# Router logits with the weights stationary: three routers of a four-layer model computed the other way round

## What was changed

The router's weights become the stationary operand (32 or 8 columns) and 512 tokens move: 2 halves x 2 x 3 = 12 products, into banks 5 and 6, as experts by tokens. ScalarE copies each half to a new tile LF, and eight plain fp32 transposes turn LF back, tile by tile, into bank 7, where the rest of the router finds the logits as it did. ScalarE makes these copies ahead of the router's own activation (Exp or Sigmoid).

```diff
+        LF = A.take("LF", [E, T])
...
             if f.router:
+                for h in range(2):
+                    act.wait_ge(s.lf, h + 1)
+                    nc.scalar.activation(LF[:, h * HALF:(h + 1) * HALF], c.PS[0:E, 5 + h, :], ACT.Copy).then_inc(s.lfd, 1)
                 f.router_scalar(act, nc, c, s, RW=RW, RWH=RWH, EX=EX, SC=SC, PR=PR, E=E, n_small=n_small)
...
             if f.router:
                 pe.wait_ge(s.lsub, 1)
+                for h in range(2):
+                    mm3(nc, c.PS[0:E, 5 + h, :], RWH, RWL, c.XTH, c.XTL,
+                        [((slice(None), k, slice(None)), (slice(None), k, slice(h * HALF, (h + 1) * HALF)))
+                         for k in range(KT)]).then_inc(s.lf, 1)
                 for t in range(NT):
-                    mm = mm3(nc, c.PS[:, 7, t * E:(t + 1) * E], c.XTH, c.XTL, RWH, RWL,
-                             [(x, (slice(None), k, slice(None))) for k, x in enumerate(xt_tile(t))])
+                    if t % 4 == 0:
+                        pe.wait_ge(s.lfd, t // 4 + 1)
+                    mm = nc.tensor.transpose(c.PS[:, 7, t * E:(t + 1) * E], LF[:, t * P:(t + 1) * P], c.ident[0:E, 0:E])
                 mm.then_inc(s.lg, 1)
```

More of the change, by code:

```diff
@@ L797 @@
 FFN_SEMS = ("raw0 raw1 deq wh wl gu sig h hh hl down acc xres "
-            "lg lmax lsub lexp lsum lrec lpr ltop ltops lrep lsel gsum grec gate fold foldw lora small sentinel")
+            "lg lmax lsub lexp lsum lrec lpr ltop ltops lrep lsel gsum grec gate fold foldw lora small sentinel lf lfd")
 def ffn(nc, c, A, name, f):
```

## What the kernel has to compute

```python
# second layer (32 experts, 6 chosen)
weights = jax.nn.softmax(flat @ Wr, axis=-1)             # flat: (1024, 256), Wr: (256, 32)
top_w, top_idx = jax.lax.top_k(weights, TOP_K)
...
# third layer (8 experts, 2 chosen)
router_logits = xf @ gate_weight.T + xf @ gate_delta.T   # gate_delta = 2 * lora_B @ lora_A
probs = jax.nn.softmax(router_logits.astype(jnp.float32), axis=-1)
...
# fourth layer (8 experts, 2 chosen)
logits = jnp.einsum('td,ed->te', X, gate_w)
scores = jax.nn.sigmoid(logits)
```

## The kernel as it stood

| what | value |
|---|---|
| median of 3 runs | 2713.25 us (2712.65 to 2714.1) |
| the profiled execution's own time | 2717.09 us |
| span of the profiled execution | 2715.3 us |
| TensorE busy | 2497.8 us (92% of the span) |
| VectorE / ScalarE busy | 1741.4 us (64%) / 1309.3 us (48%) |
| granted clock, mean of the span | 0.961 |
| router of layer 2, 1704.7 to 1715.2 us | TensorE busy 10.32 of 10.50 us, granted clock 0.50 |
| router of layer 3, 2172.7 to 2183.2 us | TensorE busy 10.37 of 10.50 us, granted clock 0.50 |
| router of layer 4, 2525.8 to 2534.3 us | TensorE busy 8.40 of 8.50 us, granted clock 0.62 |

### One profiled run, no edit

How to read it: one execution, slowest core, us unless ns; L and a number is a source line. 1 busy time by engine, 2 the same in 40 slices (tenths; PEclk the granted TensorE clock), 3 DMA queues, 4 the chain that set the end, 5 groups by cost and what they waited for, 6 DMA issues and landing times. The chain is left out here.

```text
span 2715.3 us, 48100 instructions
## 1 busy us (share of the span) xinstructions
PE 2497.8 (92%) x17004; PEld 2002.9 (74%) x17004; DVE 1741.4 (64%) x3450; ACT 1309.3 (48%) x2700; POOL 478.1 (18%) x638
## 2 busy tenths in 40 slices
PE   6999999999999898999999997999978897999898
PEld 5978889788898776666666665888877686666676
DVE  6666566675666566666666665666665456777676
ACT  3554545545455435556555554333344132777333
POOL 2011010110101013122222210122222023220111
PEclk9999999999999898999999999899989688999899
DMA  2000000000000001011000000111110100100111
GB/s 61 17 4 15 8 15 15 4 15 14 9 0 0 29 22 40 22 26 26 19 19 21 17 17 13 35 46 46 46 31 5 54 0 21 33 20 19 33 32 31
DMA packets 38795, 61.38 MB, mean 23 GB/s; under 512 B 9348, under 2 KB 23092, under 8 KB 37492
## 3 DMA queue, kind: packets, MB, share of 16 engines
q1 hardware_dynamic: 38660, 59.57, 7.8%
HBM read 45.53 MB, written 1.05 MB: 17 GB/s over the span
## 5 line engine op out<-in xcount | busy, mean ns | idle before, releaser
L163 PE MATMUL PS<-XTH,WH 128*128 128x512 f32 (+1 forms) x688 | 277.6, 403 | 19.0 <-DVE QTL L690 11.3
L376 DVE TENSOR_REDUCE negmax<-PS 128x1 f32<-128x1024 f32 x128 | 156.7, 1224 | 205.8 <-PE PS L272 205.8
L163 PE MATMUL PS<-XTL,WH 128*128 128x512 f32 (+1 forms) x688 | 274.8, 399 | 0.0
L163 PE MATMUL PS<-XTH,WL 128*128 128x512 f32 (+1 forms) x688 | 274.0, 398 | 0.0
L356 ACT ACTIVATE PTH<-PS 128x512 fp32r<-128x512 f32 x256 | 139.1, 596 | 248.4 <-PE PS L289 248.4
L1912 DVE COPY PT<-PS 128x512 f32<-128x512 f32 (+3 forms) x176 | 93.9, 533 | 217.6 <-PE PS L1992 216.7
L919 ACT ACTIVATE SIG<-PS 128x512 f32<-128x512 f32 (+1 forms) x140 | 83.5, 597 | 263.3 <-PE PS L163 263.3
L999 DVE SCALAR_TENSOR_TENSOR X<-PS,G,X 128x256 f32<-128x256 f32 x496 | 204.9, 475 | 1.7 <-PE PS L163 1.7
L388 DVE TENSOR_TENSOR PTL<-PS,PTH 128x512 fp32r<-128x512 f32 x256 | 163.8, 682 | 11.9 <-ACT PTH L356 11.9
L163 PE MATMUL PS<-DH,HH 128*128 128x256 f32 (+1 forms) x560 | 159.5, 285 | 6.8 <-DVE HL L986 6.8
L163 PEld LDWEIGHTS PS<-XTH,WH 128*128 128x128 f32 (+1 forms) x688 | 124.3, 181 | 56.2 <-DVE QTL L690 14.7
(11 more groups left out here) (309 smaller groups left out, 7203.2 us busy)
## 6 DMA issues: line engine op xcount, KB each, us to landing
raw<-f_wgu SPq DMA_DIRECT2D x34, 256.0 KB
raw<-a_w SPq DMA_DIRECT2D x8, 1024.0 KB, 5.0
raw<-f_wgu SPq DMA_DIRECT2D x28, 176.0 KB
rawd<-f_wd SPq DMA_DIRECT2D x34, 128.0 KB
rawo<-a_wo SPq DMA_DIRECT2D x16, 256.0 KB, 2.6
CH<-QH SPq DMA_DIRECT2D x32, 128.0 KB, 2.3
CL<-QL SPq DMA_DIRECT2D x32, 128.0 KB, 2.3
raw<-a_w SPq DMA_DIRECT2D x8, 384.0 KB, 3.1
```

The lines of the kernel that those rows point to most:

```text
L163: mm = nc.tensor.matmul(out, a[la], b[rb], start=start and n == 0, stop=stop and n == len(parts) - 1)
L376: nc.vector.tensor_reduce(c.negmax[:, n % RING:n % RING + 1], unit_scores(c, p, n), AX.X, ALU.max, negate=True).then_inc(s.max, 1)
```

## Timing with the edit

Change in run time: -0.42%.

The changed kernel took 2702.21 us (median of 6 runs, 2697.83 to 2707.72) against 2712.95 us (6 runs, 2712.0 to 2717.75): a ratio of 0.9958, 95% interval 0.9948 to 0.9969, which is 11.4 us or 0.42% faster (the medians alone differ by 10.7 us; here and below the savings in us are those of the ratio).

What follows compares the result with a forecast made beforehand. The prediction took TensorE alone to set the pace at the three routers. Savings of 4.0 us at each of the first two and 3.5 us at the third sum to 11.5 us, giving 2701.5 us, range 2696.5 to 2706.5 us.

Steps and rivals of the forecast that it cites:

- TensorE alone sets the pace at the routers, and what they save shifts all that follows: At the three routers: VectorE and ScalarE wait 29.6 us in all for logits; later work should shift by the saving.
- A router takes 6.5 us in layers 2 and 3: At each of the first two routers: 6.5 us instead of 10.5, so 4.0 us saved at each.
- The 4.4 us for twelve products: Inside a router: 8 products of 512 columns at 0.43 us and 4 at 0.23 us, 4.4 us.
- Layer 4 takes about 5 us instead of 8.5, with its table load now behind the copy: At the third router, partly at full clock: about 5 us instead of 8.5, 3.5 us saved.
- Experts' products may start at a higher clock, worth 1 us: Expert products behind the routers: may begin at a higher clock, perhaps another 1 us where they are waited for.
- Slower if products into only 32 or 8 output rows take several times as long: At the routers: 1.7 us per product, about 12 us more each, near 2749 us; slower by over 0.2% given 0.04.

Runs made afterwards that it cites:

- the repeats: The changed kernel run again with no edit, against the kernel before: 2703.83 us against 2716.17 us, ratio 0.9956.

## Afterwards

### Why the prediction was right in its time, and where a step missed

The forecast was 11.5 us saved, 2701.5 us; measured were 11.4 us and 2702.21 us. The main cause of the 11.4 us: the logits of the three routers come earlier, because twelve products of 512 columns take the place of 48 short ones with a weight load of 128 columns each. From the first product to the step that reads the logits the changed kernel took 5.64, 5.66 and 4.87 us instead of 10.43, 10.41 and 8.61 us: 13.3 us (about 13 us in the repeats, where layer 2 took some 6.05 us). With the change made at the router of layer 2, 3 or 4 alone, the kernel was 5.2, 4.9 and 4.3 us faster (each uncertain by about 2.5 us), and the blocks of the other two routers took what they took before.

- *TensorE alone sets the pace at the routers, and what they save shifts all that follows.* The first half is right. The second is nearly right: the three blocks became 2.7, 4.5 and 4.7 us shorter (averages over the profiles with and without the new router, leaving out layer 2 of the changed kernel's first profile, whose expert loop ran faster as a repeat did not), 11.9 us of some 13 us. This step failed right behind the routers. In layer 2 TensorE finished gate and up early and then idled 2.4 us, instead of 0.7, until VectorE had the first hidden part (the product of gate and up). The clock fell to 1.2 GHz, so most of the first down products went 0.21 us apart instead of 0.12 and the next gate products 0.43 instead of 0.23. In the profiles that this 2.7 us is taken from the logits came 4.4 us earlier; 1.7 us of that were lost. In layer 4 the same happened in two of three profiles, after an idle time of 1.75 us instead of 0.28, and cost 1.5 us there. With the idle times of all three layers filled by unused products, the blocks took 5.5 us less in all than in a repeat of the changed kernel, of which 3.5 to 5 us belong to the filling.
- *A router takes 6.5 us in layers 2 and 3.* Over-sized by 0.9 us: the four last transposes were put at 0.25 us each and took 0.43 us together, and the waits between the steps, put at 0.5 us, came to 0.3 us. The 4.4 us for twelve products, eight at 0.43 us and four at 0.23 us, and the 0.6 us of the copy were right in the first profile; in layer 2 of three others ten products went at the low clock, and the router took some 6.05 us. So a router saved 4.4 to 4.9 us, not 4.0; that and the loss behind the routers offset each other. That the total came out so close is in part luck.
- *Layer 4 takes about 5 us instead of 8.5, with its table load now behind the copy.* Measured 4.87 instead of 8.61 us, 3.74 us saved; the sigmoid started 0.84 us after the last transpose, as the table load ended.
- *Experts' products may start at a higher clock, worth 1 us.* In layer 4 they did: gate and up of unit 0 went 0.23 us apart from the start, instead of 0.43 us for the first nine, and VectorE's first hidden part came 4.7 us earlier, 1 us more than the logits. In two of three profiles the clock that fell behind it took this gain back. In layer 3 they did not: as before, they started at 1.2 GHz after a wait for GpSimd (4.0 us, before 3.7), and the clock rose after nine products instead of six.
- *Slower if products into only 32 or 8 output rows take several times as long.* They don't: 0.43 and 0.23 us apart, as with 128 rows.

How much is the clock and how much the number of products? In layer 2 eight of the twelve new products, two thirds of the work, took 3.4 us at 1.2 GHz; two thirds of the 48 old ones took about 6.9 us at the same clock. There the form itself is the gain, and the rise of the clock within the router adds about 4 x (0.43 - 0.23) = 0.8 us in the first profile, less in the others. In layer 4 it is mostly the clock: the new products ran at 2.4 GHz throughout, while the old ones began there, 0.11 us apart, and fell to 0.21 us. At 0.11 us the 48 would take about 5.3 us (an estimate) against 8.6 measured. But the old form did not keep that clock when the idle time ahead of it was filled with unused products: the clock fell again about 1 us into layer 2's router, and the kernel gained nothing sure (0.9993 of before, 0.9984 to 1.0002).

The Trainium skill, page "TensorE: Matmul & The Clock Gate", section "LDWEIGHTS (loading the stationary operand)", says that a weight load costs by its columns and not by its partitions. The trace agrees in most places: in the expert products loads of 128 columns from 88 and from 128 partitions took 190 ns alike, those ahead of the transposes 132 to 140 ns from 8 and from 32 partitions alike, and the new router's loads of 8 or 32 columns from 128 partitions 86 to 170 ns over both clocks, against 186 to 333 ns for 128 columns before. But 132 to 140 ns is less than the 190 ns of 128 columns from 128 partitions at the same clock; whether the partitions or the kind of product make that difference, no run here shows. The same page, section "What's actually happening", says that the low clock is the default and that recent activity lifts it. The new products agree with that: in layer 2, after 4.19 us of idle TensorE, eight to ten of them go 0.43 us apart and the rest mostly 0.23 us. The old router with the filled start does not follow it, and the measurement decides: the profile has TensorE busy for 7.00 of 7.00 us there, at 1.2 GHz. Why the clock fell under the short products stays open.

Open too: why an expert loop takes 4.20 us a unit in one execution and 4.24 us in another; both paces occur with the old routers and with the new ones.

### What to carry to other kernels

When few weight columns meet many rows, make the few the stationary operand and stream the rows: it trades 48 short products, each with its weight load, for 12 long ones here, and the turn back cost one copy (0.6 us), 0.43 us of transposes and 0.3 us of waits. Measured here on routers with 32 and 8 columns, from the first product to the step that reads the logits: 10.4 us became 5.5 to 6.1 us. After such a gain, look at the next wait of the same engine: an engine that finishes earlier may wait longer, and TensorE may restart from that wait at half its clock (here after 2.4 us each time, after 1.75 us in two of three profiles). Before crediting a change with the difference of two profiles, compare stretches that it doesn't touch: here 17.9 us between two profiles held some 6 us that no router had made.

### What the runs showed of the hardware

- A TensorE that the profile shows busy need not have the full clock: the 48 short products of layer 3 ran 10.37 of 10.50 us busy at 1.2 GHz, and when the clock was raised ahead of those of layer 2, it fell again about 1 us into them.
- The same kernel's runs spread by 10 to 12 us (the changed kernel 2697.8 to 2707.7 us in one measurement, 2698.0 to 2710.05 us in another), and longer spans go with lower mean granted clocks: 2696.0 and 2697.4 us at 0.969, 2705.9 us at 0.965. With the idle times filled, five runs lay within 2.8 us.
- Four fp32 transposes of 32 x 128 or 8 x 128 take 0.41 to 0.43 us together, each about 0.2 us long and starting 0.1 us or less behind the one before.
